# Reordering the steps of a software-pipelined mixer on VectorE, ScalarE and TensorE

**Trace summary.** One profiled execution on the slowest core, in us unless ns is written; L12 is line 12 of the kernel. 1 busy time (PEld: TensorE's weight loads), 2 busy tenths in 40 slices (PEclk: granted clock), 3 DMA queues, 4 the chain that ended last, 5 costly groups with the idle time before them and its releaser, 6 DMA issues. The chain is left out here.

```text
span 1275.5 us, 29036 instructions
## 1 busy us (share of the span) xinstructions
PE 1166.7 (91%) x9822; PEld 999.1 (78%) x9823; DVE 777.3 (61%) x1483; ACT 711.1 (56%) x1320; POOL 498.5 (39%) x531
## 2 busy tenths in 40 slices
PE   2698998898988898899788999999999999999998
PEld 1477777777777777777667999899999989999997
DVE  5578888888878878887747663344433333333332
ACT  2566655767655667666435774454544444444543
POOL 0333334333434423342303775154444444444421
PEclk9888888998888989988869999999999999999999
DMA  5121122221022222112222552133222222333325
GB/s 171 42 59 33 44 75 76 76 74 54 22 72 74 74 74 74 35 41 67 67 92 76 199 198 81 47 50 49 46 46 47 47 48 47 49 49 49 58 43 165
DMA packets 61987, 88.97 MB, mean 70 GB/s; under 512 B 8882, under 2 KB 52578, under 8 KB 61874
## 3 DMA queue, kind: packets, MB, share of 16 engines
q1 hardware_dynamic: 44290, 65.64, 15.9%
q0 software_dynamic: 17072, 20.61, 10.3%
q10 hardware_dynamic: 576, 2.09, 0.5%
HBM read 56.41 MB, written 26.88 MB: 65 GB/s over the span
## 5 line engine op out<-in xcount | busy, mean ns | idle before, releaser
L331 PE MATMUL bank<-scratch,ffn_lo 128*128 128x256 f16 x1008 | 277.1, 275 | 0.0
L1397 ACT ACTIVATE scratch<-bank 128x512 f32<-128x512 f32 x220 | 130.8, 595 | 262.3 <-PE bank L331 245.0
L1449 DVE SCALAR_TENSOR_TENSOR scratch<-scratch 128x512 f16<-128x512 f32 x220 | 152.2, 695 | 173.2 <-ACT scratch L1402 173.2
L329 PE MATMUL bank<-scratch,ffn_hi 128*128 128x256 f16 x880 | 241.4, 274 | 6.3 <-DVE scratch L1442 6.2
L329 PE MATMUL bank<-ffn_hi,scratch 128*128 (+1 forms) x880 | 239.9, 273 | 4.5 <-DVE scratch L1457 4.5
L330 PE MATMUL bank<-scratch,ffn_hi 128*128 128x256 f16 x880 | 241.3, 274 | 0.0
L331 PE MATMUL bank<-ffn_hi,scratch 128*128 (+1 forms) x880 | 239.9, 273 | 0.0
L330 PE MATMUL bank<-ffn_lo,scratch 128*128 (+1 forms) x880 | 239.9, 273 | 0.0
L1358 POOL DMA_INDIRECT h_sum<-scratch x78 | 125.6, 1610 | 207.0 <-DVE scratch L1464 195.1
L329 PE MATMUL bank<-scratch 128*128 128x256 f16 (+3 forms) x512 | 153.8, 312 | 27.4 <-PEq L186 24.3
L330 PE MATMUL bank<-scratch 128*128 128x256 f16 (+3 forms) x512 | 154.1, 309 | 0.0
(11 more groups left out here) (222 smaller groups left out, 2564.5 us busy)
## 6 DMA issues: line engine op xcount, KB each, us to landing
scratch<-in_x SPq DMA_DIRECT2D x16, 768.0 KB, 5.9
scratch<-in_w_ffn SPq DMA_DIRECT2D x16, 640.0 KB, 5.3
ffn_lo<-in_w_ffn SPq DMA_DIRECT2D x16, 512.0 KB, 4.9
h_sum<-scratch SPq DMA_DIRECT2D x29, 256.0 KB, 3.1
ffn_hi<-ffn_hi SPq DMA_DIRECT2D x16, 448.0 KB, 6.2
x_rows<-scratch SPq DMA_DIRECT2D x16, 256.0 KB, 4.3
scratch<-x_rows SPq DMA_DIRECT2D x16, 256.0 KB
scratch<-h_sum SPq DMA_DIRECT2D x16, 256.0 KB, 2.8
```

The lines of the kernel that those rows point to most:

```text
L329: pe.matmul(out, a[0], b[0], start=start, stop=False, skip_group_check=True)
L331: return pe.matmul(out, a[1], b[0], start=False, stop=stop, skip_group_check=True)
L1397: A(hs[n % 2], H[n][:, :], ACT.Silu, scale=inv1).then_inc(s_silu, 1)
L1449: STT(hT[r][1][:, c, :], hs[n % 2].rearrange("p (c t) -> p c t", c=2), S_FH, hT[r][0][:, c, :], ALU.mult, ALU.subtract).then_inc(s_hl, 1)
```

**Starting point.**

| what | before |
|---|---|
| time, median of 3 runs (lowest to highest) | 1276.44 us (1273.25 to 1277.43) |
| the profiled execution's own time | 1277.25 us |
| its span in the profile | 1275.5 us |
| TensorE (PE) busy | 1166.7 us, 91% |
| VectorE (DVE) busy | 777.3 us, 61% |
| ScalarE (ACT) busy | 711.1 us, 56% |
| GpSimd (POOL) busy | 498.5 us, 39% |
| 100 to 700 us: PE, DVE, ACT, POOL busy | 536.4, 475.2, 371.8, 208.9 us of 600 |
| 100 to 700 us: granted TensorE clock | 0.90 |
| 780 to 1275 us: PE busy, granted clock | 489.7 us of 495, 1.00 |

**Computes.**

```python
gray  = einsum('bchw,c->bhw', x, w)
h     = abs(conv(gray, scharr)).sum(1) / 2
u     = layernorm(h)
z, x, B, C, dd_dt, dd_A, trap, angles = split(u @ w_in.T)
dt, A, tr = softplus(dd_dt + bias), min(-softplus(dd_A), -1e-4), sigmoid(trap)
theta = cumsum(tanh(angles) * dt * pi)
# scan over tokens: state decays by exp(A*dt), B and C are rotated by theta
y     = scan(...) + D * x
h     = h + (y * silu(z)) @ w_out.T
h     = h + experts(layernorm(h))       # 1 shared and 8 routed experts, top 2
```

**Patch.**

`ORDER` is rewritten, and some of VectorE's pieces are cut in two so that each part has its own place in it. A pair of heads (`k`) becomes the sum with the common part (`f`) and the product with the decay (`m`); `f0` now runs a step ahead, before `u`. The gates (`pa`) become the copy out of PSUM (`pa`) and the softplus (`sp`), with `m1` and the grey sum (`greyv`) between them. The weights' split (`wv`) moves on VectorE from before `y3` into the next step, behind `uT`. The output product and its addition (`t2`) move on TensorE and VectorE from the end of a step into the next one, behind `k0`. ScalarE does `uT` before `h0`, and in `pa` the three functions of the gates before the copy of the rotary rows. All instructions are the same as before.

```diff
-        ORDER = ["k0", "turn", "dx", "h0", "ln2", "uT", "n2", "y0", "k1", "grey", "pa", "y1", "k2", "split", "pb",
-                 "px", "t3", "y2", "k3", "pc", "z0", "cg", "lg", "w", "y3", "xg", "xb", "th", "t1", "sin", "conv", "z1",
-                 "bt", "ln1", "xi", "u", "t2"]
-        STAGE = {n: "A" for n in ("grey", "split", "conv", "ln1", "u")}
-        STAGE.update({n: "C" for n in ("k0", "k1", "k2", "k3", "y0", "y1", "y2", "y3", "w", "t1", "t2", "dx")})
-        STAGE.update({n: "D" for n in ("ln2", "n2", "t3", "lg")})
+        ORDER = ["k0", "m0", "t2", "turn", "dx", "ln2", "uT", "wv", "h0", "n2", "y0", "k1", "grey", "f1", "pa", "m1", "greyv", "sp",
+                 "y1", "k2", "f2", "m2", "split", "pb", "px", "t3", "y2", "k3", "f3", "m3", "pc", "z0", "cg", "lg", "w", "y3", "xg",
+                 "xb", "th", "t1", "sin", "conv", "z1", "bt", "ln1", "xi", "f0", "u"]
+        STAGE = {n: "A" for n in ("grey", "greyv", "split", "conv", "ln1", "u")}
+        STAGE.update({n: "C" for n in ("k0", "k1", "k2", "k3", "f1", "f2", "f3", "m0", "m1", "m2", "m3", "y0", "y1", "y2", "y3",
+                                       "w", "t1", "dx")})
+        STAGE.update({n: "D" for n in ("t2", "ln2", "n2", "t3", "lg", "wv")})
...
             def pa(b, p):
-                act.wait_ge(s_pr, b + 1)
-                wait(act, s_bt, b)
-                wait(act, s_ct, b)
-                A(m["brcr"], R0[:, :].rearrange("p (c t) -> p c t", c=2), ACT.Copy, scale=inv).then_inc(s_brcr, 1)
-
                 act.wait_ge(s_mi, b + 1)
                 A(m["ab"], m["mi"][:, :, 0:2 * NH], ACT.Abs).then_inc(s_ab, 1)
                 act.wait_ge(s_ab, b + 1)
                 A(m["ex"], m["ab"], ACT.Exp, scale=-1.0).then_inc(s_ex, 1)
                 act.wait_ge(s_ex, b + 1)
                 A(m["ln"], m["ex"], ACT.Ln, bias=1.0).then_inc(s_ln, 1)
+                act.wait_ge(s_pr, b + 1)
+                wait(act, s_bt, b)
+                wait(act, s_ct, b)
+                A(m["brcr"], R0[:, :].rearrange("p (c t) -> p c t", c=2), ACT.Copy, scale=inv).then_inc(s_brcr, 1)
...
                     ALU.mult, ALU.add).then_inc(s_mi, 1)
+
+            def sp(b, p):
                 nw(s_mi, b)
                 nw(s_ln, b)
...
-            def pair(j):
-                def k(b, p):
+            def full(j):
+                def f(b, p):
                     for i in range(2):
                         n = NH * b + 2 * j + i
                         dve.wait_ge(s_sc, n + 1)
                         if i == j == 0:
                             nw(s_g0s, b)
                         TT(G[i][:, 0:384], G[i][:, 0:384], m["g0"][p], ALU.add).then_inc(s_full, 1)
+                return f
+
+            def masked(j):
+                def k(b, p):
                     for i in range(2):
                         n = NH * b + 2 * j + i
                         dve.wait_ge(s_mask, n + 1)
```

More of the change, by code:

```diff
@@ L411, in step @@
                         continue
-                    if STAGE.get(name) == "D" and isinstance(s, int) and s == NIMG:
+                    if name in ("ln2", "n2", "t3", "lg") and isinstance(s, int) and s == NIMG:
                         continue
-                    if name in ("grey", "split") and isinstance(s, int) and s == -2:
+                    if name in ("grey", "greyv", "split") and isinstance(s, int) and s == -2:
                         continue
@@ L863, in _ @@
                 STT(lo, w32, S_W, hi, ALU.mult, ALU.subtract).then_inc(s_lo, 1)
-            program(dve, dict(grey=grey, split=split, ln1=ln1, u=u, uT=uT, w=w, pa=pa, pb=pb, pc=pc, cg=cg, th=th, bt=bt, xi=xi, t1=t1, t2=t2, ln2=ln2, n2=n2, lg=lg, y1=lambda b, p: half(b, p, 0),
-                              y3=lambda b, p: half(b, p, 1), **{f"k{j}": pair(j) for j in range(4)}))
+            program(dve, dict(greyv=grey, split=split, ln1=ln1, u=u, uT=uT, wv=w, pa=pa, sp=sp, pb=pb, pc=pc, cg=cg, th=th, bt=bt, xi=xi, t1=t1, t2=t2, ln2=ln2, n2=n2, lg=lg, y1=lambda b, p: half(b, p, 0),
+                              y3=lambda b, p: half(b, p, 1), **{f"f{j}": full(j) for j in range(4)},
+                              **{f"m{j}": masked(j) for j in range(4)}))
         @block.tensor
```

**After the run.** Faster: a run takes 3.3% less time than it did.

| what | before | after |
|---|---|---|
| time, median of 4 runs (lowest to highest) | 1276.68 us (1273.25 to 1277.43) | 1234.45 us (1232.08 to 1236.76) |
| ratio, 95% interval | | 0.967 (0.965 to 0.9691) |
| span of the profiled execution | 1275.5 us | 1231.7 us |
| TensorE busy | 1166.7 us | 1137.7 us |
| VectorE busy | 777.3 us | 773.8 us |

A step is counted from one image's transposes of `u` to the next's. The first of these 13 steps begins at 101.2 us before and at 97.2 us after, the last ends at 589.0 and 543.2 us. So 41.8 us of the span's 43.8 come from the 13 steps, 4.1 us from the images before them, and 2.0 us are lost behind them.

What follows compares the result with a forecast made beforehand. The prediction took TensorE to set the mixer's pace, with waits caused by order. Gains of 1.5 + 0.6 + 1.7 - 0.3 = 3.5 us over 14 steady images, 49 us, gave 1227 us, range 1200 to 1256.

Steps and rivals of the forecast that it cites:

- The cause is order: Mixer, TensorE: output product runs just before the next scores, leaving a 1.8 us wait; moved behind them, it saves 1.5 us per image.
- 1.5 + 1.7 - 0.3: Mixer, per image: 1.5 us from the filled wait, 1.7 from full clock, less 0.3 for a new wait before the scores.
- The reordered waits of VectorE: Mixer: halving TensorE's gating wait by moving the weights' split, together with other reordered waits, counted as 0.6 us per image.
- The gating wait: TensorE's wait of 0.9 us per image before transposing the gated output; moving the weights' split was to halve it.
- The half clock: Clock halves after the hole for about 6.8 us per image, costing about 3.4; dips go in most images, 1.7 counted.
- The new wait ahead of the scores: TensorE, mixer: 0.3 us per image lost, since VectorE's rotation and edge sums end just as the scores now start.
- The way to slower: Late scores hold VectorE's score sum before normalised u, delaying transposes and projections 0.7 us per image: near 1286 us; slower 0.08.
- The sum: Mixer: 1.5 + 0.6 + 1.7 - 0.3 = 3.5 us for each of 14 steady images, 49 us; expert stage unchanged.

**Why the prediction was right in its time and wrong in its cause.**

The kernel became faster by 42 us, from 1276.68 to 1234.45 us. The prediction said 1227 us, with a range of 1200 to 1256 us. **The main cause is that two changes meet: on VectorE the wait of 2.2 us per image for the softplus' functions is filled with other work, and on TensorE the output product fills the hole ahead of the y product.** With these two alone the kernel took 1238.55 us, 37 us less than before (ratio 0.9698, 0.968 to 0.9716; the whole change has 0.967, 0.965 to 0.9691, so what the rest adds is not clear of noise). Stretches at half clock, which stood in each of 13 mixer steps before, stood in 4 of them after. The product alone made no measurable difference (1271.75 us, ratio 0.9991, 0.9969 to 1.0012), nor did the gates' reordering alone (1274.10 us, ratio 0.9991, 0.9978 to 1.0004). The kernel after with only VectorE's wait in the gates put back took 1278.94 us.

- **The step that failed: "The cause is order: the output product ... runs just before the scores", with TensorE alone setting the pace.** It gave 1.5 + 1.7 - 0.3 of its 3.5 us per image to the product and the clock that it frees, and named VectorE as the next limit. VectorE was a limit already. It was busy 31.0 us of a step of 37.7 us and spent 5.8 us of the rest in waits that its order imposed. With the product moved alone, TensorE's waits ahead of the y product grew from 29.7 to 41.4 us in the stretch from 100 to 700 us: it came sooner to a later pair of heads and stood there for 2.07 us, while VectorE had stood 2.17 us in the gates. 8 of 13 steps still had half clock. In the kernel after, the hole was to shrink from 1.8 to 0.3 us per image; ahead of the first pair it is gone, but 0.75 us are left ahead of a later one.
- **The reordered waits of VectorE, counted as 0.6 us per image, were mis-sized.** With all of the change but the product, the kernel took 1257.94 us, 17 us or about 1.2 us per image less than before. The product on top of that brought 23.5 us, where 2.9 us per image, 41 us, had been counted for it and the clock. With all but the gates' part the kernel took 1278.94 us.
- **The gating wait** of 0.9 us per image, which was to be halved, went almost wholly (from 12.6 to 1.5 us in all). But moving the weights' split alone brought nothing (1274.42 us, ratio 0.9987, 0.9969 to 1.0004); VectorE then waited 8.7 us in four steps for ScalarE's copies of theta.
- **The half clock.** The prediction expected the dips to go in most images, and they did: over 13 steps the granted clock rose from 0.92 to 0.98. It put 3.4 us of TensorE's time on them and counted half of that, 1.7 us, as gain. In four steady steps TensorE's busy time fell by 2.85 us per image. What this was worth in time has no single number. Filler matmuls in the hole of the kernel before brought 7 of 13 steps to full clock, and such a step was 1.0 us shorter than before; within that kernel a step with half clock took 2.0 us more than one without, and in the kernel with the gates' wait put back 1.7 us more. The 1.7 us lies between these; that the product alone would bring it was wrong. The Trainium skill ("TensorE: Matmul & The Clock Gate", section "What's actually happening") describes the throttled state as the default that activity releases. As far as activity goes this trace agrees: filler that computes nothing needed brought steps to a granted clock of 1.00 that were at 0.91 before.
- **The new wait ahead of the scores** was counted as 0.3 us per image and measured 0.5 (2.1 us in four steps, for VectorE's edge sums).
- **The way to slower,** through late scores that hold the sum ahead of `u`, did not come about: in the kernel after, TensorE waited only 0.3 us per image for `u`. It is real, though. With all of the change but the product the scores do come late, and TensorE waited 25.3 us for `u` between 100 and 600 us, 1.8 us or more per image. Putting the sum back behind `u` in the kernel after cost 15 us (1249.67 us).
- **The sum.** 3.5 us for each of 14 images was forecast; 13 steps from the third image on gave 3.2 us each (41.8 us), the images before them 4.1 us, and 2.0 us were lost behind them. That it came out near is in part luck: an over-counted product and under-counted VectorE waits offset each other.

The kernel after loses 44.5 us without the gates' part, 23.5 without the product and 15.2 with the first sum put back, 83 in all for a gain of 42. With two loops about equally long, TensorE's and VectorE's, that is no contradiction: each part is needed for the other's gain to show. What stays open is why product, gates and split together, without the early sum (1249.67 us), are slower than product and gates alone (1238.55 us). At full clock their steps are alike: 34.4 to 35.1 and 34.5 to 35.2 us. The difference goes with the granted clock of the executions, 0.964 to 0.965 against 0.968 to 0.978; of the four executions of product and gates alone the slowest took 1243.68 us at 0.968 and the fastest 1235.29 us at 0.978. That is an observation, not a test, and why the split's place would change the clock isn't shown.

**What to carry to other kernels.**

Where several engines run their own ordered lists in one software pipeline, lay out each engine's step as busy time plus waits that end in order, not only that of the engine with the most busy time: here VectorE, busy 79% of the mixer, held the step as well as TensorE at 89%. If two loops are about equally long, shortening one can show nothing (0.9991 twice), and a part that measures as nothing may be half of a gain of 3%, so try such parts together before dropping one. A long round trip to another engine (here abs, exp, a table load and ln on ScalarE for one small VectorE step) is a good place to put independent work into. When a hole is filled, see whether it is gone or has only moved: both the product alone and the filler moved it to a later pair of heads, where it was as long.

**What the runs showed of the hardware.**

A table load cost no more than its own record. In the kernel before, the ln of the gates (L531) follows its load directly, and the load the exp (L529). ScalarE, start and duration:

```profile
375.47 0.23 ACT L529 ACTIVATE scratch<-scratch 128x32 f32<-128x32 f32 x1
375.72 1.28 ACT L531 ACT_TABLE_LOAD   x1
377.02 0.23 ACT L531 ACTIVATE scratch<-scratch 128x32 f32<-128x32 f32 x1
```

From the end of one activation to the start of the next are 1.32 us, 1.28 of them the load. The Trainium skill ("ScalarE: Activation LUTs", section "What ACT_TABLE_LOAD costs") gives about 1283 ns for the load, which agrees, and some 1380 ns more for a drain. No such drain is seen here, neither before the load (0.02 us) nor behind it (0.02 us), and the measurement decides. Of VectorE's wait of 2.17 us the load is more than half.

A hole of 1.3 to 2.0 us on TensorE, amid otherwise dense work, was followed by half clock (1.2 GHz) in each of the 13 steps of the kernel before, for 6.8 us in 11 of them and for 3.4 us in two. It is no fixed rule: in the kernel with filler the same hole of 1.97 us was followed by half clock in about every second step only.

The price of such a stretch in time is not its price in TensorE's busy time. In the kernel with filler a step with half clock has 3.06 us more of busy time and is 1.97 us longer. In the kernel after it has 1.4 us more of busy time (32.92 against 31.55) and is about 1.9 us longer (35.66 us against 33.5 and 34.1, which take turns). Against the kernel before, a step of the filler kernel at full clock gains only 1.0 us.
